# Self-attention stage: one table for the order within a step, scores read in double slots, exponentials written from single banks

**Profiler page.** The page is one execution under the profiler, slowest core; times in us unless marked ns, Lnnn a source line. Parts: engine busy times, 40 slices in busy tenths (PEclk is TensorE's granted clock), DMA queues, the critical chain, the costliest instruction groups (busy, mean ns, idle before and its releaser), DMA issues. The chain is left out here.

```text
span 1704.1 us, 21228 instructions
## 1 busy us (share of the span) xinstructions
PE 1392.0 (82%) x7023; PEld 799.9 (47%) x7023; DVE 1063.8 (62%) x1890; ACT 768.3 (45%) x1008; POOL 634.8 (37%) x309
## 2 busy tenths in 40 slices
PE   5995788888888888099599279999998556999996
PEld 4884333333333332076486033333332444888885
DVE  5543777877778774357558557777774675243443
ACT  3221265666666667336437124455455315232331
POOL 1333266666666666502204124444445410010011
PEclk9998599999999999599799568999999785999998
DMA  4553511222122120443624673333320636001101
GB/s 163 193 200 140 180 49 53 63 64 64 51 69 64 56 59 20 127 174 142 224 75 182 189 185 83 89 88 89 88 52 27 235 112 249 1 1 50 50 1 50
DMA packets 90636, 172.59 MB, mean 101 GB/s; under 512 B 15780, under 2 KB 18852, under 8 KB 89000
## 3 DMA queue, kind: packets, MB, share of 16 engines
q1 hardware_dynamic: 90536, 171.30, 31.5%
HBM read 106.23 MB, written 63.96 MB: 100 GB/s over the span
## 5 line engine op out<-in xcount | busy, mean ns | idle before, releaser
L746 DVE TENSOR_REDUCE self_neg_max<-self_ps_s 128x1 f32<-128x512 f32 x512 | 321.7, 681 | 114.9 <-PE self_ps_s L596 114.8
L685 ACT ACTIVATE self_probs<-self_ps_t 128x1024 f32<-128x1024 f32 x256 | 248.3, 1021 | 144.8 <-PE self_ps_t L617 142.2
L731 POOL TENSOR_TENSOR self_partial<-self_probs 128x1024 f32<-128x1024 f32 x64 | 156.9, 2470 | 204.8 <-ACT self_probs L685 204.8
L1180 DVE TENSOR_REDUCE cross_neg_max<-cross_ps_s 128x1 f32<-128x496 f32 x256 | 171.0, 668 | 90.6 <-PE cross_ps_s L1034 89.6
L596 PE MATMUL self_ps_s<-self_k_stack,self_q_stack 48*128 48x512 f32 x512 | 181.8, 457 | 53.8 <-DVE self_neg_max L746 26.7
L1141 ACT ACTIVATE cross_probs<-cross_ps_t 128x1024 f32<-128x1024 f32 x128 | 125.3, 1021 | 151.4 <-PE cross_ps_t L1056 151.2
L1034 PE MATMUL cross_ps_s<-cross_k_stack,cross_q_stack 96*128 96x512 f32 x256 | 129.3, 514 | 55.4 <-DMA cross_k_stack<-scratch_ck 29.9
L642 PE MATMUL self_ps_o<-self_probs,self_v 128*32 128x512 f32 x1024 | 139.6, 618 | 24.3 <-DVE self_first L762 12.6
L731 POOL TENSOR_TENSOR self_partial<-self_partial,self_probs 128x1024 f32<-128x1024 f32 x64 | 156.8, 2472 | 1.3
L1164 POOL TENSOR_TENSOR cross_partial<-cross_probs 128x1024 f32<-128x1024 f32 x32 | 75.7, 2384 | 217.5 <-ACT cross_probs L1141 217.5
L596 PEld LDWEIGHTS self_ps_s<-self_k_stack,self_q_stack 48*128 48x128 f32 x512 | 81.3, 198 | 141.6 <-DVE self_neg_max L746 114.3
(11 more groups left out here) (189 smaller groups left out, 2680.0 us busy)
## 6 DMA issues: line engine op xcount, KB each, us to landing
self_q_stack<-scratch_q SPq DMA_DIRECT2D x192, 64.0 KB, 2.2
self_k_stack<-scratch_k SPq DMA_DIRECT2D x192, 64.0 KB, 2.2
cross_q_stack<-scratch_cq SPq DMA_DIRECT2D x48, 256.0 KB, 4.0
cross_k_stack<-scratch_ck SPq DMA_DIRECT2D x48, 256.0 KB, 6.1
scratch_q<-parts SPq DMA_DIRECT2D x8, 1024.0 KB, 4.0
scratch_k<-parts SPq DMA_DIRECT2D x8, 1024.0 KB, 4.0
scratch_ck<-m_parts SPq DMA_DIRECT2D x16, 512.0 KB, 2.7
scratch_cq<-m_parts SPq DMA_DIRECT2D x16, 512.0 KB, 2.7
```

The lines of the kernel that those rows point to most:

```text
L685: act.activation(probs[:, st % PB, 2 * pair:2 * pair + 2, :], slot[:, :, :], ACT.Exp, scale=SCALE).then_inc(sems["turn_read"], 1)
L731: pool.tensor_tensor(total, former if c == 1 else total, probs[:, st % PB, heads, :], ALU.add).then_inc(sems["added"], 1)
L746: dve.tensor_reduce(neg_max[:, h % 2, col:col + 1], bank[:, :], AX_X, ALU.max, negate=True).then_inc(sems["scores_read"], 1)
L1180: dve.tensor_reduce(neg_max[:, h % 2, col:col + 1], bank[:, 0:NK], AX_X, ALU.max, negate=True)
```

**Old kernel.**

| | before |
|---|---|
| median of 3 runs | 1711.42 us (1706.05 to 1717.9) |
| profiled execution | 1705.77 us, span 1704.1 us |
| PE busy over the span | 1392.0 us (82%) |
| DVE busy | 1063.8 us (62%) |
| ACT busy | 768.3 us (45%) |
| POOL busy | 634.8 us (37%) |

**Task.**

```python
q = (x @ Wq.T).reshape(b, t, 2 * H, HD)          # H = 16, HD = 16, rotary next
k = (x @ Wk.T).reshape(b, t, 2 * H, HD)
v = (x @ Wv.T).reshape(b, t, H, 2 * HD)
...
s1 = einsum('bthd,bshd->bhts', q1, k1) * scale;  p1 = softmax(s1);  o1 = einsum('bhts,bshd->bthd', p1, v)
s2 = einsum('bthd,bshd->bhts', q2, k2) * scale;  p2 = softmax(s2);  o2 = einsum('bhts,bshd->bthd', p2, v)
attn = o1 - lam * o2
attn = attn * rsqrt(mean(attn * attn, -1) + EPS) * gamma * (1 - LAMBDA_INIT)
return attn.reshape(b, t, -1) @ Wo.T
```

**Patch.** The scores of one block of 128 queries for both halves of the stack (`g`) go to one double slot of two banks, of which there are two, and one VectorE reduction of 128 x 1024 takes the maxima of both. The shifted scores, the sums and the mean square use three single banks, each with its own release, and each ScalarE exponential is 128 x 512. A table `ORDER` gives the order within each of a group's four steps, and one generator `plan()` drives TensorE, ScalarE and VectorE by it. The lead of scores before the first step is 18 entries of the new stream (17 pairs and one transposition) where it was 28 of the old one (27 single ones and one transposition). GpSimd's additions are as before, except for the index that they wait for.

```diff
-    TAIL = 6
-    SLOTS, PB, NS, NT = 4, 4, 3, 2
+    SLOTS, PB, NT = 4, 4, 3
...
-        ps_s = [ctx.enter_context(nc.psum_tensor(f"self_ps_s{n}", [P, S], F32)) for n in range(NS)]
-        ps_t = [ctx.enter_context(nc.psum_tensor(f"self_ps_t{n}", [P, 2, S], F32)) for n in range(NT)]
+        ps_s = [ctx.enter_context(nc.psum_tensor(f"self_ps_s{n}", [P, 2, S], F32)) for n in range(2)]
+        ps_t = [ctx.enter_context(nc.psum_tensor(f"self_ps_t{n}", [P, S], F32)) for n in range(NT)]
...
         stream = []
         for h in range(NH):
-            stream += [("scores", h, i, n, g) for i in range(2) for n in range(TT) for g in range(2)]
+            stream += [("scores", h, i, n) for i in range(2) for n in range(TT)]
             if h:
-                stream.insert(len(stream) - 4 * TT + 2, ("maxima", h - 1))
+                stream.insert(len(stream) - 2 * TT + 1, ("maxima", h - 1))
         stream.append(("maxima", NH - 1))
-        LEAD, SHARE = 28, (5, 4, 4, 4)
-        uses, taken = {-1: stream[:LEAD]}, LEAD
-        for st in range(STEPS + TAIL):
-            uses[st] = stream[taken:taken + SHARE[st % TT]]
-            taken += SHARE[st % TT]
+        LEAD = 18
         use_at = {key: i for i, key in enumerate(stream)}
-        products = {st: [] for st in range(STEPS + TAIL)}
-        for h in range(NH):
-            products[TT * h + TT + 1].append(("sums", h))
-            for c in range(TT):
-                products[TT * h + c + 2].append(("pv", h, c))
-        product_at = {key: i for i, key in enumerate(
-            k for st in range(STEPS + TAIL) for k in products[st] if k[0] == "pv")}
-        normalised = {TT * h + TT + 2: h for h in range(NH)}
-        squared = {2 * TT * g + 2 * TT + 3: g for g in range(NH // 2)}
-        rms_of = {2 * TT * g + 3 * TT: g for g in range(NH // 2)}
-        finished = {2 * TT * g + 3 * TT + 1: g for g in range(NH // 2)}
+        ORDER = (("left", "rms", "scores", "scores", "right", "products"),
+                 ("left", "scores", "finish", "scores", "sums", "scores", "right", "quotient", "products"),
+                 ("left", "scores", "scores", "squares", "right", "products"),
+                 ("left", "scores", "scores", "right", "products"))
+        LAG = 2
+        def plan():
+            at = LEAD
+            for st in range(STEPS + 2 * TT):
+                h, c = divmod(st, TT)
+                for what in ORDER[c]:
+                    if what == "scores":
+                        if at < len(stream):
+                            yield what, stream[at]
+                        at += 1
+                    elif what in ("left", "right"):
+                        if st < STEPS:
+                            yield "exp", (st, ("left", "right").index(what))
+                    elif what == "products":
+                        if 0 <= st - LAG < STEPS:
+                            yield what, divmod(st - LAG, TT)
+                    elif what in ("sums", "quotient"):
+                        if 0 <= h - 1 < NH:
+                            yield what, h - 1
+                    elif what == "squares":
+                        if h % 2 == 0 and h >= 2:
+                            yield what, h // 2 - 1
+                    elif h % 2 and h >= 3:
+                        yield what, (h - 3) // 2
         turns = []
-        for st in range(STEPS + TAIL):
-            if st < STEPS:
-                turns += [("exp", st, pair) for pair in range(2)]
-            if st in rms_of:
-                turns.append(("rms", rms_of[st]))
-            turns += [key for key in products[st] if key[0] == "sums"]
+        for what, key in plan():
+            if what == "exp":
+                turns += [("exp", key[0], 2 * key[1] + g) for g in range(2)]
+            elif what in ("sums", "rms"):
+                turns.append((what, key))
         turn_at = {key: i for i, key in enumerate(turns)}
...
                 def run(key):
                     i = use_at[key]
-                    if i >= NS:
-                        pe.wait_ge(sems["scores_read"], i - NS + 1)
-                    bank = ps_s[i % NS]
+                    if i >= 2:
+                        pe.wait_ge(sems["scores_read"], i - 1)
+                    slot = ps_s[i % 2]
                     if key[0] == "scores":
-                        _, h, pair, n, g = key
-                        if pair == 0 and n == 0 and g == 0:
+                        _, h, pair, n = key
+                        if pair == 0 and n == 0:
                             pe.wait_ge(stack_in[h % SLOTS], 12 * DMA * (h // SLOTS + 1))
-                        rows = slice(g * HALF, g * HALF + STACK)
-                        pe.matmul(bank[:, :], q_stack[rows, h % SLOTS, pair, n * P:(n + 1) * P],
-                                  k_stack[rows, h % SLOTS, pair, :], start=True, stop=True
-                                  ).then_inc(sems["scores_ready"], 1)
+                        for g in range(2):
+                            rows = slice(g * HALF, g * HALF + STACK)
+                            mm = pe.matmul(slot[:, g, :], q_stack[rows, h % SLOTS, pair, n * P:(n + 1) * P],
+                                           k_stack[rows, h % SLOTS, pair, :], start=True, stop=True)
+                        mm.then_inc(sems["scores_ready"], 1)
                     else:
-                        pe.wait_ge(sems["scores_read"], use_at["scores", key[1], 1, TT - 1, 1] + 1)
-                        pe.transpose(bank[0:16, 0:P], neg_max[:, key[1] % 2, :], ident[:, :]
+                        pe.wait_ge(sems["scores_read"], use_at["scores", key[1], 1, TT - 1] + 1)
+                        pe.transpose(slot[0:16, 0, 0:P], neg_max[:, key[1] % 2, :], ident[:, :]
                                      ).then_inc(sems["scores_ready"], 1)
 
                 def turn_free(key):
@@ -611,16 +626,16 @@
                     h, c = divmod(st, TT)
                     if c == 0 and pair == 0:
                         pe.wait_ge(bias_in[h % SLOTS], 4 * DMA * (h // SLOTS + 1))
-                    slot = turn_free(("exp", st, pair))
                     for g in range(2):
+                        bank = turn_free(("exp", st, 2 * pair + g))
                         rows = slice(g * HALF, g * HALF + ROWS)
-                        mm = pe.matmul(slot[:, g, :], k_stack[rows, h % SLOTS, pair, c * P:(c + 1) * P],
-                                       q_stack[rows, h % SLOTS, pair, :], start=True, stop=True)
-                    mm.then_inc(sems["turn_ready"], 1)
+                        pe.matmul(bank[:, :], k_stack[rows, h % SLOTS, pair, c * P:(c + 1) * P],
+                                  q_stack[rows, h % SLOTS, pair, :], start=True, stop=True
+                                  ).then_inc(sems["turn_ready"], 1)
 
...
-                for key in uses[-1]:
-                    run(key)
-                for st in range(STEPS + TAIL):
-                    for pair in range(2):
-                        if st < STEPS:
-                            shifted(st, pair)
-                        for key in uses[st][2 * pair:2 * pair + 2]:
-                            run(key)
-                    if st in rms_of:
-                        g = rms_of[st]
-                        bank = turn_free(("rms", g))[:, 0, :]
-                        pe.wait_ge(sems["squares_done"], g + 1)
+                for item in stream[:LEAD]:
+                    run(item)
+                for what, key in plan():
+                    if what == "scores":
+                        run(key)
+                    elif what == "exp":
+                        shifted(*key)
+                    elif what == "products":
+                        product(*key)
+                    elif what == "sums":
+                        sums(key)
+                    elif what == "rms":
+                        bank = turn_free(("rms", key))
+                        pe.wait_ge(sems["squares_done"], key + 1)
                         pe.matmul(bank[:, :], head_mean[:, :], squares[:, :], start=True, stop=True
                                   ).then_inc(sems["turn_ready"], 1)
-                    for key in products[st]:
-                        if key[0] == "sums":
-                            sums(key[1])
-                        else:
-                            product(*key[1:])
-                    for key in uses[st][4:]:
-                        run(key)
...
-                            slot = ready(("exp", st, pair))
-                            act.activation(probs[:, st % PB, 2 * pair:2 * pair + 2, :], slot[:, :, :], ACT.Exp,
-                                           scale=SCALE).then_inc(sems["turn_read"], 1)
+                for what, key in plan():
+                    if what == "exp":
+                        st, pair = key
+                        if st >= PB and pair == 0:
+                            h, c = divmod(st - PB, TT)
+                            act.wait_ge(sems["products_done"], st - PB + 1)
```

(101 more changed lines are left out.)

1 line of the change is left out of this document (removed).

**Forecast.** It took the order in which TensorE and VectorE hand three score banks to and fro as the bound; 1.5 us less per group x 32 = 48 us gave 1664 us, with 8 chances in 10 between 1638 and 1700 us.

**Effect.** Change in run time: +2.6%.

| | before | after |
|---|---|---|
| median | 1708.74 us (1702.16 to 1717.9) | 1753.41 us (1751.01 to 1756.47) |
| profiled span | 1704.1 us | 1751.2 us |
| PE busy | 1392.0 us | 1452.0 us |
| DVE busy | 1063.8 us | 1093.3 us |
| ACT busy | 768.3 us | 786.6 us |

The changed kernel is slower: its ratio to the kernel before is 1.026, with a 95% interval of 1.021 to 1.031. The forecast had been about as large a change, the other way. Each ratio in this document sets executions in the chip's ordinary, faster state against such executions of the kernel before taken alongside, so it can differ a little from the quotient of two medians.

A forecast was written before the change was run, and what follows sets the result against it.

The forecast's parts named there:

- The sizes: Self-attention: one reduction of 1024 about 1.17 us for two of 0.62; an exponential of 512 about 0.57, for 0.97 for 1024.
- A plain step: Self-attention, steps without sums or mean square: from about 2.95 to about 2.4 us, bounded by VectorE and ScalarE nearly alike.
- The other two steps: Self-attention, steps with sums and mean square: some 0.3 us less each, since ScalarE's logarithm still waits for TensorE's sums.
- The step that failed: Sum over a self-attention group: 2 x 0.55 + 2 x 0.3 = 1.7 us, less a few tenths for lost overlap.
- The rival that was named: Self-attention: single banks keep TensorE waiting for exponentials, ScalarE becomes the chain; group 15.2 us, whole 1724; no chance of its own.

**Why the prediction was wrong.**

**The main cause.** The changed order puts two small VectorE operations, the combination of the two maps and the last product, beside GpSimd's additions, and both read two tensors of SBUF. Each is held until the addition that runs has ended: the median combination took 2776 ns for 864 before. With these two replaced by copies of one tensor (reductions over a length of 1), and the order, the banks and the additions as in the changed kernel, it took 1639.4 us instead of 1753.4. The Trainium skill, SBUF — State Buffer, section "SBUF: two separate sides", says that VectorE and GpSimd share a pair of ports under an exclusive lock, which a VectorE operation in a 2-port performance mode or with two SBUF inputs needs, and that whichever engine is first holds it for a whole instruction. The traces agree: a combination issued at 465.86 us ended 0.55 us after the addition that ran since 465.71, and a one-input copy issued 0.35 us behind the start of an addition took 0.68 us.

In the kernel before, both operations met additions as well, but later into them. There the last product was issued 1.50 us into an addition of 2.37 us and took 1.43 us; in the changed kernel the combination was issued 0.15 us into one and took 2.77 us.

```profile
L770 DVE SCALAR_TENSOR_TENSOR self_diff<-self_second,self_neg_lam,self_first x16: 752/864/1199, 234.7 to 685.2; 128x512 f32<-128x512 f32 x16
```

```profile
L779 DVE SCALAR_TENSOR_TENSOR self_diff<-self_second,self_neg_lam,self_first x16: 752/2776/2797, 230.2 to 729.7; 128x512 f32<-128x512 f32 x16
```

These are the combination before and after, with its shortest, median and longest time in ns and its first and last start. There is one for two groups, so the 15 intervals give the time of a group: 15.02 us before ((685.2 - 234.7) / 30), 16.65 us after ((729.7 - 230.2) / 30), and 13.05 us with one-input copies ((620.4 - 228.9) / 30). The last combination starts 44.5 us later than before, of 47.1 us in the profiled span: the loss lies in this stage.

**Where the time of a group went.** TensorE's busy share between 300 and 600 us splits each group:

| per group | TensorE busy | idle | sum | clock |
|---|---|---|---|---|
| before | 12.98 us | 2.04 us | 15.02 us | 0.99 |
| after | 15.13 us | 1.52 us | 16.65 us | 0.82 |
| after, one-input copies | 12.77 us | 0.28 us | 13.05 us | 0.98 |

The change did cut the idle time, as meant. What it lost is busy time, 2.15 us per group for the same matmuls. A clock of 0.82 means 36% of a group, 6.0 us, at 1.2 GHz; half of that, 3.0 us, is by this estimate the most that the lower clock can cost. Against the copies, the held operations cost 3.60 us per group: 1.24 us of idle time and 2.36 us of slower matmuls. The hold itself is at most 1.8 us per group ((2527 - 686 + 2413 - 676) / 2 ns), so half or more of the 3.60 us came by another way, and the busy times put it down to the clock. Between 300 and 600 us the clock fell 15 times, against twice in the kernel before and once with the one-input copies. It fell after stretches in which TensorE ran dry behind a held operation (busy 1.31 of 3.40 us before the fall near 471.3 us), and then the same products took 1.93 us instead of 1.06. The Trainium skill, TensorE: Matmul & The Clock Gate, section "What's actually happening", says that the array runs throttled by default and that activity releases it; the trace agrees as far as it goes: TensorE was busy all the time from 472 to 478 us at 0.50, and from 479 us on the clock was 1.00.

**The sizes.** The prediction took two reductions of 512 at 0.62 us each against one of 1024 at 1.17; the trace has one at 1.216 us on average and two back to back in 2.35, so this size was right. It took an exponential of 512 at 0.57; the mean is 0.594 us, and four back to back took 2.07 us, 0.52 each. It forecast that a group falls by 1.5 us, with 1664 us in all. With the hold removed, a group falls by 1.97 us and the kernel takes 1639 us, so the gain was there, and larger than forecast. But it lay elsewhere. A plain step fell from 2.95 to 2.69 us and not to 2.4 (products at 448.41 and 451.10 us with one-input copies): two of them give 0.5 us of the 1.97 and not 1.1. The other two steps then give the remaining 1.45 us, for a forecast of 0.6. That the two errors partly cancel is luck.

**The step that failed.** The prediction's sum had a term for the steps with sums and mean square, a gain of "some 0.3 us each", and nothing for their small VectorE operations, as if these kept their old prices. The new table puts the combination and the last product into a group's second step, where GpSimd starts adding, and both are held for most of an addition. The warning stood in the kernel before: the last product took 1342 ns on average for 512 elements, twice an operation of the same size from PSUM (681 ns for the quotient). The hold, put at nothing, cost 3.6 us per group. So a group rose by 1.63 us (15.02 to 16.65) where a fall of 1.5 was forecast. The sum also put a slower clock at nothing, though the granted clock averaged 0.82 between 300 and 600 us.

**The rival that was named.** It had three single banks keep TensorE waiting for exponentials, with 1724 us. At the new order it isn't what happened: the version with one-input copies has the same banks, the weight loads for the shifted scores still wait 50.0 us for exponentials in it, and it took 1639 us. At the old order the banks do lose: the new banks with the order of the kernel before took 1756.0 us, and 1751.8 us without additions. There the same weight loads wait 84.7 us for exponentials, but whether this is what costs wasn't isolated. So the new banks gain nothing without the new order. The new order with the old banks took 1812.8 us with the additions in place; what it would take without the hold wasn't measured.

**Two checks on the cause.** Without GpSimd's additions the changed kernel took 1639.4 us and the kernel before 1706.5 us (ratio 0.998, 0.995 to 1.002), so the additions cost 114 us in the changed kernel and nothing measurable in the kernel before. Two attempts to move the operations away from the additions kept everything computed and reached 1712.8 and 1702.0 us. In both at least one operation still met an addition and took over 2.5 us: the table orders the work of each engine, and doesn't say where GpSimd is when VectorE comes to it. What a version would take in which both are clear of the additions was not measured; 1639 us is with the subtraction and the scaling left out. Nor was the clock held up by itself, so its share is a reading of busy and idle time, not an experiment.

**What to carry to other kernels.**

When an order changes, list the VectorE operations whose tensors all lie in SBUF, those with two inputs first, and look at what GpSimd does at their new places. A mean well above the shortest of the same line says that they are already held. To price the hold, replace such an operation by a reduction over a length of 1, which wasn't held here; it changes no order and no wait. A `TENSOR_SCALAR` wouldn't do, as it was held with one input. And where TensorE is nearly full, read the granted clock by stretch: here the holds came with 1.24 us more of idle time per group and 2.36 us more of busy time.

**What the runs showed of the hardware.**

- An operation with one input in PSUM and one in SBUF wasn't held: a quotient of the changed kernel, issued at 449.53 us and so 1.49 us into an addition of 2.36 us, took 0.68 us. The quotients took 692 and 678 ns on average.
- An operation with one SBUF input can be held: a `TENSOR_SCALAR` of 128x496 took 1.39 us beside a subtraction on GpSimd and 0.54 us at the least, while a reduction beside an addition took 0.68 us.
- The clock's fall was out of proportion to the idle time. Before, TensorE idled 2.04 us per group at a clock of 0.99, in pauses of at most 0.80 us; after, it idled 1.52 us at 0.82, with eight pauses of about 1.7 us between 300 and 600 us. Long pauses aren't needed, though: the new banks with the old order had none over 0.76 us in that stretch, and a clock of 0.83. What makes the clock fall isn't settled by these runs.
- What a hold costs depends on its place: with the combination and the last product moved to the start of a group's first step, both still took 2.64 us, but the clock was 0.95 and the kernel took 1702.0 us, where the changed kernel took 1753.4 us.
